# Time mixing: the reciprocals of half of the tokens formed on GpSimd, and the output product issued behind the transpositions

## The edit

The reciprocal and the output ratio of tokens 0 to 127 of a turn stay on VectorE. Those of tokens 128 to 255 go to GpSimd: an integer seed from the bits of the denominator and three Newton steps, then the product with the gated numerator, eleven instructions of 128x128, ten of them followed by a wait for the instruction itself. The gated numerator gets its own double buffer, and the denominator a second one. The factor 0.5 moves from the output ratio into the output matrix `Wo`. On TensorE the output product of turn t-1 stands behind the transpositions of turn t+2 and waits for both halves.

```diff
--- before.py
+++ after.py
@@ -85,6 +85,7 @@
 
 
 RSQRT_STEPS = 11
+RECIPROCAL_SEED = 2129859011.0
 
 
 def rsqrt(v, step, y, a, t):
@@ -783,14 +784,17 @@
         kmin, kv = sb("kmin", [P, seq]), sb("kv", [P, seq])
         kc, th, o = ([sb(f"{k}{i}", [P, seq]) for i in range(2)] for k in ("kc", "th", "o"))
         sk, skv = sb("sk", [P, seq + 1]), sb("skv", [P, seq + 1])
-        den, num, inv = sb("den", [P, seq]), sb("num", [P, seq]), sb("inv", [P, seq])
-        denk, keps, nmean = sb("denk", [P, seq]), sb("keps", [P, 1]), sb("nmean", [P, K.tiles, 1])
+        den, num = sb("den", [P, seq]), sb("num", [P, seq])
+        gated = [sb(f"gated{i}", [P, seq]) for i in range(2)]
+        inv1, inv2, near = sb("inv1", [P, P]), sb("inv2", [P, P]), sb("near", [P, P])
+        denk = [sb(f"denk{i}", [P, seq]) for i in range(2)]
+        keps, nmean = sb("keps", [P, 1]), sb("nmean", [P, K.tiles, 1])
         pkv = [ps(f"pkv{i}", [P, 2, seq]) for i in range(2)]
         px, pr, pO, pw = ps("px", [P, seq]), ps("pr", [P, seq]), ps("pO", [P, R, D]), ps("pw", [P, 4, P])
         s = c.enter_context(semaphores(nc, name, (
             "loaded", "w_turned", "w_ready", "setup", "set_chain", "xn_ready", "xn_turned", "xs_ready",
             "w_mixed", "proj_done", "kmin_ready", "kc_ready", "th_ready", "chain", "kv_ready", "o_ready", "out_done",
-            "x_written", "turn", "shift_set", "den_ready", "denk_ready")))
+            "x_written", "turn", "shift_set", "den_ready", "denk_ready", "gated", "inv_chain", "o2_ready")))
         block = c.enter_context(nc.Block())
 
         @block.sync
@@ -823,18 +827,19 @@
                         pe.matmul(to, wnow[:, i, :], x[:, 1:seq + 1], start=True, stop=False)
                         m = pe.matmul(to, wbefore[:, i, :], x[:, 0:seq], start=False, stop=True)
                     m.then_inc(s["proj_done"], 1)
-                if prev:
-                    pe.wait_ge(s["o_ready"], t)
-                    after(pe, s["x_written"], t - 1)
-                    for j in range(R):
-                        m = pe.matmul(pO[:, j, :], o[1 - par][:, j * P:(j + 1) * P], wT[:, 3, :], start=True, stop=True)
-                    m.then_inc(s["out_done"], 1)
                 if pre:
                     pe.wait_ge(s["xn_ready"], t + 3)
                     after(pe, s["xs_ready"], t + 2)
                     for j in range(R):
                         m = pe.transpose(px[:, j * P:(j + 1) * P], xn[:, j, :], K.ident[:])
                     m.then_inc(s["xn_turned"], 1)
+                if prev:
+                    pe.wait_ge(s["o_ready"], t)
+                    pe.wait_ge(s["o2_ready"], t)
+                    after(pe, s["x_written"], t - 1)
+                    for j in range(R):
+                        m = pe.matmul(pO[:, j, :], o[1 - par][:, j * P:(j + 1) * P], wT[:, 3, :], start=True, stop=True)
+                    m.then_inc(s["out_done"], 1)
 
             slots(pe, n, body, ahead=2)
 
@@ -846,7 +851,8 @@
             act.activation(decay[:], tdec[:], ACT.Exp, scale=-1.0)
             act.activation(first[:], first[:], ACT.Exp).then_inc(s["setup"], 1)
             act.wait_ge(s["w_turned"], 1)
-            act.copy(wT[:], pw[:]).then_inc(s["w_ready"], 1)
+            act.copy(wT[:, 0:3, :], pw[:, 0:3, :])
+            act.activation(wT[:, 3, :], pw[:, 3, :], ACT.Copy, scale=0.5).then_inc(s["w_ready"], 1)
 
             act.wait_ge(s["shift_set"], 2)
 
@@ -859,11 +865,12 @@
                     m.then_inc(s["xn_ready"], 1)
                 if cur:
                     act.wait_ge(s["den_ready"], t + 1)
-                    after(act, s["o_ready"], t)
-                    act.activation(denk[:], den[:], ACT.Identity, bias=keps[:]).then_inc(s["denk_ready"], 1)
+                    after(act, s["o_ready"], t - 1)
+                    after(act, s["o2_ready"], t - 1)
+                    act.activation(denk[par][:], den[:], ACT.Identity, bias=keps[:]).then_inc(s["denk_ready"], 1)
                 if nxt:
                     act.wait_ge(s["proj_done"], t + 2)
-                    after(act, s["o_ready"], t)
+                    after(act, s["gated"], t)
                     act.activation(th[1 - par][:], pr[:], ACT.Tanh, scale=0.5).then_inc(s["th_ready"], 1)
                     act.wait_ge(s["kmin_ready"], t + 2)
                     act.activation(kc[1 - par][:], kmin[:], ACT.Exp).then_inc(s["kc_ready"], 1)
@@ -912,11 +919,13 @@
                 if cur:
                     ch.step(v.scalar_tensor_tensor(num[:], kv[:], first[:], skv[:, 0:seq], ALU.mult, ALU.add))
                     v.wait_ge(s["th_ready"], t + 1)
-                    v.scalar_tensor_tensor(num[:], th[par][:], 1.0, num[:], ALU.add, ALU.mult)
+                    after(v, s["o2_ready"], t - 1)
+                    v.scalar_tensor_tensor(gated[par][:], th[par][:], 1.0, num[:], ALU.add, ALU.mult).then_inc(s["gated"], 1)
                     v.wait_ge(s["denk_ready"], t + 1)
-                    ch.step(v.reciprocal(inv[:], denk[:]))
+                    ch.step(v.reciprocal(inv1[:], denk[par][:, 0:P]))
+                    v.wait_ge(s["gated"], t + 1)
                     after(v, s["out_done"], t - 1)
-                    v.scalar_tensor_tensor(o[par][:], num[:], 0.5, inv[:], ALU.mult, ALU.mult).then_inc(s["o_ready"], 1)
+                    v.tensor_tensor(o[par][:, 0:P], gated[par][:, 0:P], inv1[:], ALU.mult).then_inc(s["o_ready"], 1)
                     ch.end()
                 if prev:
                     v.wait_ge(s["out_done"], t)
@@ -928,6 +937,29 @@
                         v.bn_stats(K.stats[:, (t - 1) * R + j, :], K.X[:, (t - 1) * R + j, :])
 
             slots(v, n, body, ahead=2)
+
+        @block.gpsimd
+        def _(pool):
+            ch = Chain(pool, s["inv_chain"], 10)
+            half = slice(P, 2 * P)
+
+            def body(t, par):
+                pool.wait_ge(s["denk_ready"], t + 1)
+                after(pool, s["o2_ready"], t)
+                d = denk[par][:, half]
+                ch.begin(t)
+                ch.step(pool.tensor_scalar(inv2[:].bitcast(I32), d.bitcast(I32), -1.0, RECIPROCAL_SEED, ALU.mult, ALU.add))
+                for _ in range(3):
+                    ch.step(pool.tensor_tensor(near[:], d, inv2[:], ALU.mult))
+                    ch.step(pool.tensor_scalar(near[:], near[:], -1.0, 2.0, ALU.mult, ALU.add))
+                    ch.step(pool.tensor_tensor(inv2[:], near[:], inv2[:], ALU.mult))
+                pool.wait_ge(s["gated"], t + 1)
+                after(pool, s["out_done"], t - 1)
+                pool.tensor_tensor(o[par][:, half], gated[par][:, half], inv2[:], ALU.mult).then_inc(s["o2_ready"], 1)
+                ch.end()
+
+            for t in range(n):
+                body(t, t % 2)
```

## The computation

```python
def _L1_attn_ref(xq, xk, xv, time_decay, time_first, time_mix_k, time_mix_v, time_mix_r, Wk, Wv, Wr, Wo):
    x = xq
    xx = jnp.pad(x, ((0, 0), (1, 0), (0, 0)))[:, :T]
    k = jnp.einsum('btc,dc->btd', x * time_mix_k + xx * (1 - time_mix_k), Wk)
    v = jnp.einsum('btc,dc->btd', x * time_mix_v + xx * (1 - time_mix_v), Wv)
    r = jnp.einsum('btc,dc->btd', x * time_mix_r + xx * (1 - time_mix_r), Wr)
    sr = jax.nn.sigmoid(r)
    kc = jnp.exp(jnp.minimum(k, RWKV_K_CLAMP)).transpose(0, 2, 1)
    kv = kc * v.transpose(0, 2, 1)
    ...
    wkv = dconv(kv)                  # decaying sum over the tokens before
    wk = dconv(kc) + RWKV_K_EPS
    out = sr * (wkv / wk).transpose(0, 2, 1)
    return jnp.einsum('btc,dc->btd', out, Wo)
```

## The kernel as it stood

| what | us |
| --- | --- |
| time, median of 3 runs (lowest to highest) | 3695.02 (3691.69 to 3699.05) |
| the profiled execution: its own time / its span | 3695.9 / 3694.1 |
| TensorE matmul busy, whole span | 3130.7 (85%) |
| VectorE busy, whole span | 2726.3 (74%) |
| ScalarE busy, whole span | 1801.1 (49%) |
| GpSimd busy, whole span | 463.1 (13%) |
| of 2570 to 2600 us (30 us of time mixing): VectorE / TensorE / ScalarE / GpSimd busy | 27.20 / 15.97 / 10.56 / 0.00 |
| granted TensorE clock in 2510 to 2540, 2540 to 2570, 2570 to 2600 us | 0.73, 0.74, 1.00 of full speed |

### Profiler output for the unedited kernel

How to read it: one execution, slowest core, us unless ns; L and a number is a source line. 1 busy time by engine, 2 the same in 40 slices (tenths; PEclk the granted TensorE clock), 3 DMA queues, 4 the chain that set the end, 5 groups by cost and what they waited for, 6 DMA issues and landing times. The chain is left out here.

```text
span 3694.1 us, 65889 instructions
## 1 busy us (share of the span) xinstructions
PE 3130.7 (85%) x18091; PEld 2231.8 (60%) x18091; DVE 2726.3 (74%) x7413; ACT 1801.1 (49%) x3859; POOL 463.1 (13%) x600
## 2 busy tenths in 40 slices
PE   4999999898999999799999757926659999995591
PEld 3666666555666666577777544615447777765361
DVE  5777777676777777688888666869968888868495
ACT  2343333353333333477777624533327777763363
POOL 0000000000000000100100062400010000104341
PEclk8999999999999999799999857957879999995695
DMA  4333333102333333111111112120001111101223
GB/s 127 114 110 110 115 109 116 31 0 76 111 115 109 116 108 106 23 23 22 23 23 23 35 47 56 51 55 0 0 17 24 22 22 22 24 17 57 54 59 105
DMA packets 192134, 219.73 MB, mean 59 GB/s; under 512 B 36395, under 2 KB 118003, under 8 KB 191987
## 3 DMA queue, kind: packets, MB, share of 16 engines
q1 hardware_dynamic: 177058, 197.36, 18.8%
q0 software_dynamic: 12800, 19.31, 1.7%
q10 hardware_dynamic: 2128, 1.37, 0.2%
HBM read 165.53 MB, written 26.15 MB: 52 GB/s over the span
## 5 line engine op out<-in xcount | busy, mean ns | idle before, releaser
L467 ACT ACTIVATE silu_f<-pg_f 128x512 f32<-128x512 f32 x512 | 306.2, 598 | 728.0 <-PE pg_f L402 727.4
L493 DVE TENSOR_TENSOR gated_f<-silu_f,pu_f 128x512 f32<-128x512 f32 x512 | 350.9, 685 | 278.4 <-PE pu_f L402 191.1
L451 PE MATMUL po_f<-hid_f,wd 128*128 128x512 f32 x1024 | 523.9, 593 | 2.1 <-DVE hid_f L501 1.9
L1300 DVE TENSOR_REDUCE nmax_g2a<-p_g2a 128x2 f32<-128x512 f32 x512 | 341.5, 688 | 75.1 <-PE p_g2a L1088 74.3
L1300 DVE TENSOR_REDUCE nmax_g1a<-p_g1a 128x2 f32<-128x512 f32 x512 | 341.2, 688 | 74.3 <-PE p_g1a L1088 73.5
L501 DVE TENSOR_TENSOR hid_f<-gated_f,wide_f 128x512 f32<-128x512 f32 x512 | 353.9, 691 | 43.3 <-DVE biased_f L550 7.7
L400 PE MATMUL pg_f<-xTh_f,wgh 128*128 128x512 f32 x512 | 367.6, 718 | 0.0
L1229 ACT ACTIVATE probs_g2a<-p_g2a 128x512 f32<-128x512 f32 x512 | 290.2, 608 | 88.3 <-PE p_g2a L1078 87.8
L1229 ACT ACTIVATE probs_g1a<-p_g1a 128x512 f32<-128x512 f32 x512 | 290.1, 608 | 87.3 <-PE p_g1a L1078 87.0
L1078 PE MATMUL p_g2a<-qD_g2a,kT_g2a 128*128 128x512 f32 x512 | 237.0, 464 | 0.7 <-ACT probs_g2a L1229 0.6
L1078 PE MATMUL p_g1a<-qD_g1a,kT_g1a 128*128 128x512 f32 x512 | 236.7, 463 | 0.7 <-ACT probs_g1a L1229 0.6
(11 more groups left out here) (507 smaller groups left out, 6687.3 us busy)
## 6 DMA issues: line engine op xcount, KB each, us to landing
wide_f<-wrow_f SPq DMA_DIRECT2D x1024, 128.0 KB, 2.9
qD_g1a<-qT_g1a SPq DMA_DIRECT2D x256, 48.0 KB
qD_g2a<-qT_g2a SPq DMA_DIRECT2D x256, 48.0 KB
xb_g1e<-moe_sorted SPq DMA_DIRECT2D x72, 66.0 KB, 1.9
xb_g2e<-moe_sorted SPq DMA_DIRECT2D x72, 66.0 KB, 1.9
yg_g1e<-moe_result SPq DMA_DIRECT2D x8, 520.0 KB, 4.0
yg_g2e<-moe_result SPq DMA_DIRECT2D x8, 520.0 KB, 3.9
out_dram<-X SPq DMA_DIRECT2D x1, 4096.0 KB, 15.9
```

What stands on the lines that cost most here:

```text
L451: pe.matmul(po[:], K.wd[:, p, :], hid[p % HB][:], start=(p == 0), stop=(p == pairs - 1)).then_inc(s["down_done"], 1)
L467: act.activation(silu[p % 2][:], pg[p % 2][:], ACT.Silu).then_inc(s["silu_done"], 1)
L493: v.tensor_tensor(gated[p % 2][:], silu[p % 2][:], pu[p % 2][:], ALU.mult).then_inc(s["gated_done"], 1)
L1300: v.tensor_reduce(nmax[:, :, h], p1[h % 2][:], AX.X, ALU.max, negate=True).then_inc(s["nmax_done"], 1)
```

## A guess before measuring

VectorE was to set the pace, capped by GpSimd and low-clock TensorE: two thirds of turns at 5.9 to 6.0 us, a third at 6.8, mean 6.25; 17 us less over 30 turns, about 2 back: 3678 us, between 3664 and 3693.

## On the chip

About level: a run takes 0.38% less time than it did.

The changed kernel takes 3680.86 us (median of 16 runs, 3676.52 to 3689.85); the kernel before, run beside it, took 3694.87 us (16 runs, 3691.69 to 3700.96). The ratio is 0.9962 with a 95% interval of 0.9955 to 0.997: 14.0 us less.

What follows compares the result with a forecast made beforehand.

Steps and rivals of the forecast that it cites:

- cap by TensorE's clock: Time mixing: at the low clock the loop projections, kmin, kc, xs holds about a third of turns at 6.8 us.
- VectorE loses about 1.05 us a turn: Time mixing on VectorE: halved reciprocal saves about 0.85 us, halved output product another 0.2; a turn of about 5.8 us.
- GpSimd takes 5 to 6 us a turn and only caps the gain: Time mixing on GpSimd: products 0.42 to 0.53 us, scalar steps 0.3, ten dependent steps some 0.1 each; pipelined two turns deep.
- strongest way to the other side: GpSimd steps 0.66 us with waits and contention, 7.3 us a turn, kernel near 3712 us; slower by over 0.2%: 0.10.
- The earlier transpositions spare 0.2 us in such turns: TensorE in low-clock turns of time mixing: transpositions issued earlier spare the projections loop some 0.2 us.
- The last turn hands back 2 us: Last turn of time mixing: its output waits for GpSimd's whole chain, giving back about 2 us.

## Review

### Why the prediction came close, and which step missed

The change made the kernel 14.0 us faster, 3694.87 to 3680.86 us (ratio 0.9955 to 0.997), and the prediction said 3678 us, 3664 to 3693. The main cause is as forecast: VectorE sets the pace of time mixing (busy for 160.68 of 180 us there, with no lasting wait), and half of its reciprocals left it (1746 to 944 ns a turn). What kept the gain at half of what the shorter VectorE program was worth was forecast wrongly: the sum held a cap by TensorE's clock that hardly bound, and it lacked the slowing of VectorE by GpSimd, 0.47 us a turn.

- **VectorE loses about 1.05 us a turn (predicted), a turn of about 5.8 us.** It lost 0.91 us: the reciprocal went from 1746 to 944 ns, 0.80 less and not 0.85, and the output ratio from 425 to 315 ns, 0.11 less and not 0.2. With GpSimd's Newton steps left out, the output ratio took 292 ns, the turn was 5.93 us and the kernel took 3664.74 us. That is what the shorter VectorE program is worth when the steps do not disturb it.
- **GpSimd takes 5 to 6 us a turn and only caps the gain (predicted).** The size was right: 5.06 us busy and 0.83 us of gaps, 0.08 us for each of the ten dependent steps where the forecast put 0.1 without a row for it. But it does not cap by its pace; it waited for the next denominator 31 times, 15.3 us in all. It caps by slowing VectorE. The means of the second scan (686 to 895 ns), the first scan (684 to 752), the denominator (486 to 570) and the numerator (477 to 526) grew though their code did not change. With the Newton steps left out they were back at 685, 683, 485 and 475 ns, and with ten fills of about the same duration in their place, which read nothing, at 685, 684, 485 and 488 ns, a turn of 5.94 us and 3669.31 us. Against the run without steps the disturbance costs 6.40 - 5.93 = 0.47 us a turn, 31 x 0.47 = 14.6 us: half of what the shorter program would have brought. The prediction knew contention only as something that slows GpSimd, in its strongest way to the other side; on VectorE it had no term for it. That other way itself, steps of 0.66 us with their waits, 7.3 us a turn and a kernel of 3712 us, did not come: 5.06 + 0.83 us over eleven instructions is 0.54 us each.
- **TensorE at the low clock keeps a third of the turns at 6.8 us (predicted).** This is the step that failed. The loop (TensorE's projections, then `kmin`, VectorE's clamp of the projected keys, then ScalarE's exponential `kc` and its copy `xs`, for which the next projections wait) exists, but it rarely bound. The timeline of the changed kernel (start, us, engine, line) has two turns, not a third of 31, in which all projections ran at the low clock. They begin at 2550.91 and 2609.08 us, and this is the second, with a granted clock of 0.50 from 2609.1 to 2614.5 us:

```profile
2609.08 1.22 PE L827 MATMUL pkv_r<-xs_r,wnow_r 128*128 128x256 f32 x2 [1.32 <-ACT xs_r L880]
...
2613.50 1.06 PE L828 MATMUL pr_r<-xs_r,wbefore_r 128*128 128x256 f32 x2
...
2614.60 0.42 DVE L918 TENSOR_SCALAR kmin_r<-pkv_r 128x256 f32<-128x256 f32 x1 [0.65 <-PE pr_r L828]
```

  Projections begun at 2609.08 us kept `kmin` waiting for 0.65 us, those of the other turn for 0.60; the next projections came 6.71 and 6.89 us after them. From 2484 to 2690 us VectorE waited for the projections in these two turns alone, 1.2 us. Even in turns of 5.93 us, with the Newton steps left out, the projections are named ahead of `kmin` five times, 1.3 us in all, and only one of these waits, 0.49 us, is longer than the 0.20 us that stand there behind the scan. In seven turns there the matmuls were at the low clock early in the projections and came back to the high one within them:

```profile
2508.40 1.22 PE L827 MATMUL pkv_r<-xs_r,wnow_r 128*128 128x256 f32 x2 [2.45 <-ACT xs_r L880]
...
2510.26 1.06 PE L827 MATMUL pkv_r<-xs_r,wnow_r 128*128 128x256 f32 x2
...
2511.72 0.59 PE L827 MATMUL pr_r<-xs_r,wnow_r 128*128 128x256 f32 x2
...
2513.11 0.42 DVE L918 TENSOR_SCALAR kmin_r<-pkv_r 128x256 f32<-128x256 f32 x1 [0.19 <-DVE skv_r L914]
```

  Two matmuls of a projection start at 2508.40 us and take 1.22 us together; from 2511.72 us on such a pair takes 0.59 us (granted clock 0.50, then 1.00), and `kmin` at 2513.11 us waited for the scan before it on VectorE, not for TensorE. The step took a turn of 7.0 us at the low clock in the profile before for the length of the loop, and a mean over matmuls (465 ns against 379 at the median) for a share of whole turns. But in that profile, from 2478 us on, only five turns had all their projections at the low clock, and `kmin` had waited only 0.19 us in the turn that was read, the usual gap. The same 7.0 us stand between projections in a stretch at the high clock (timeline of the kernel before, granted clock 1.00):

```profile
2570.93 0.70 PE L823 MATMUL pkv_r<-xs_r,wnow_r 128*128 128x256 f32 x2 [0.70 <-ACT xs_r L873]
...
2577.93 0.69 PE L823 MATMUL pkv_r<-xs_r,wnow_r 128*128 128x256 f32 x2 [3.31 <-ACT xs_r L873]
```

  The `kmin` of that turn waited for the scan on VectorE, 0.20 us. So 7.0 us was the pace of VectorE and not of the clock. With only the output product moved behind the transpositions in the kernel before, the profiled run had a mean granted clock of 0.91 in 2490 to 2670 us, against 0.85 in the profile before, and the time did not differ (3693.54 us beside 3693.70); one trace each does not show that the new order raised the clock. Why low stretches ended sooner in the shorter turns was not isolated.
- **The earlier transpositions spare 0.2 us in such turns (predicted).** The kernel before with only this new order took 3693.54 us beside 3693.70 (ratio 0.9986 to 1.001), and the changed kernel with the old order put back 3680.68 us. It is worth nothing that can be measured.
- **The last turn hands back 2 us (predicted).** From the last `denk` (ScalarE's sum with epsilon) to the last residual sum on VectorE it took 2697.9 - 2692.5 = 5.4 us before and 2684.1 - 2676.7 = 7.4 us after: 2.0 us.

That the sum came out near is partly luck. It forecast 0.57 us a turn, from 6.82 to 5.9 or 6.0 us on two thirds of the turns and nothing on a third; 0.47 us on the mean turn was measured, because VectorE's own instructions grew. The cap by the clock that hardly bound made the mean turn about 0.3 us longer in the sum (6.25 us against 5.9 to 6.0), and so stood in for most of the 0.47 us of disturbance that it lacked. Its terms, 17 us less and 2 us back, give 3680 us and not the 3678 that it names. 31 x 0.47 less 2.0 makes 12.6 us of the 14.0; the rest is within the interval of the ratio.

### What to carry to other kernels

Work moved from VectorE to GpSimd has two prices: GpSimd's own time, and the time that VectorE's instructions with two SBUF operands gain while GpSimd reads beside them; here the second took back half (0.47 of 0.93 us a turn). Count those instructions before moving anything, and compare unchanged lines in the two traces afterwards. Before a loop read off a profile is called a cap, see how long the pacing engine waited for it in that turn, and count the turns in which it did; a mean over instructions is no share of turns.

### What the runs showed of the hardware

The disturbance is selective. VectorE's instructions with two operands in SBUF grew beside GpSimd's Newton steps, the second scan most (686 to 895 ns), while `kmin` (425 to 425 ns), `kv` with one operand in PSUM (396 to 391 ns) and the reciprocal (945 ns without the steps, 944 with them) did not. Fills, which only write, left the scans at 684 and 685 ns. GpSimd was slowed too: its step with one tensor operand took 297 ns at its shortest and 448 ns on the mean. The timeline of the changed kernel shows which of the two engines pays (start, us, engine, line):

```profile
2490.73 0.52 POOL L958 TENSOR_TENSOR o_r<-gated_r,inv_r 128x128 f32<-128x128 f32 x1
2490.86 0.94 DVE L914 TENSOR_TENSOR_SCAN skv_r<-decays_r,kv_r 128x256 f32<-128x256 f32 x1
...
2510.02 0.68 DVE L914 TENSOR_TENSOR_SCAN skv_r<-decays_r,kv_r 128x256 f32<-128x256 f32 x1
...
2534.30 0.69 DVE L909 TENSOR_TENSOR_SCAN sk_r<-decays_r,kc_r 128x256 f32<-128x256 f32 x1 [0.18 <-issue]
2534.32 0.77 POOL L954 TENSOR_SCALAR near_r<-near_r 128x128 f32<-128x128 f32 x1
```

As a rule the one that came to the other took longer. In 26 of the 32 turns the second scan began 0.12 to 0.13 us after GpSimd's last product, which then had about 0.39 us left, and took 0.94 to 0.95 us; in the other six nothing ran on GpSimd beside it, and it took 0.68 to 0.69. At 2534.30 us the first scan came first and kept its 0.69 us, and the GpSimd step, with one tensor operand, paid with 0.77. Where the two started within 0.03 us of each other, either could pay.

The Trainium skill, page "GPSIMD Engine Reference", section "8. Key points", says that GpSimd shares its SBUF interfaces with VectorE and that the contention is with VectorE instructions in a two-port mode or with two SBUF inputs; on the second kind the traces agree, with the numbers above. Steps with one tensor operand can hold VectorE up as well: a first scan that began at 2508.25 us, 0.05 us into such a step, took 0.79 us. Starting GpSimd's last product at another moment, clear of the second scan, was not tried.
